# DRAM-to-DRAM copies cut into rows of 8192 bytes, and the last image ranked one turn earlier

**Profiler page.** The page is one execution under the profiler, slowest core; times in us unless marked ns, Lnnn a source line. Parts: engine busy times, 40 slices in busy tenths (PEclk is TensorE's granted clock), DMA queues, the critical chain, the costliest instruction groups (busy, mean ns, idle before and its releaser), DMA issues. The chain is left out here.

```text
span 258.6 us, 2465 instructions
## 1 busy us (share of the span) xinstructions
PE 156.3 (60%) x780; PEld 101.9 (39%) x780; DVE 145.1 (56%) x339; ACT 148.0 (57%) x195; POOL 80.6 (31%) x94
## 2 busy tenths in 40 slices
PE   0011313717648995989689598878958105776760
PEld 0010112514534743556374365548446005444430
DVE  3974889799498359777957965750481200030320
ACT  2870999987686598866967987432260002233310
POOL 0041463943810931580194128313000100060101
PEclk9999999999999998665775775676597755699997
DMA  7999999999989999999999999999999998879303
GB/s 263 425 429 426 428 428 410 404 400 438 468 341 469 392 388 444 412 411 427 440 406 403 431 456 351 340 355 341 384 352 367 348 381 346 340 220 427 150 41 162
DMA packets 7932, 95.98 MB, mean 371 GB/s; under 512 B 1136, under 2 KB 1136, under 8 KB 2160
## 3 DMA queue, kind: packets, MB, share of 16 engines
q1 hardware_dynamic: 5328, 76.96, 74.5%
q0 software_dynamic: 2592, 18.88, 18.8%
HBM read 86.39 MB, written 47.19 MB: 517 GB/s over the span
## 5 line engine op out<-in xcount | busy, mean ns | idle before, releaser
L318 ACT ACTIVATE junk<-x,neg_first 128x1536 uint8<-128x1536 f32 x48 | 75.1, 1566 | 16.9 <-DVE neg_first L409 7.8
L398 DVE TENSOR_REDUCE pooled<-x 128x96 f32<-128x1536 f32 x34 | 58.3, 1741 | 14.3 <-DMA x<-in_x 13.9
L492 DVE SCALAR_TENSOR_TENSOR sel<-pairs,coef,sel 128x1024 f32<-128x1024 f32 x18 | 22.7, 1280 | 60.3 <-PE pairs L648 60.2
L342 ACT ACTIVATE sel_t<-pairs,shift,rstd 128x1024 f32<-128x1024 f32 (+7 forms) x32 | 24.4, 829 | 42.0 <-PE pairs L617 42.0
L617 PE MATMUL pairs<-small,sel 128*128 128x128 f32 x144 | 27.2, 353 | 16.0 <-DMA sel<-in_patches,index 14.7
L286 POOL TENSOR_TENSOR sum<-x 128x768 f32<-128x768 f32 x14 | 25.4, 1811 | 34.4 <-issue 23.1
L617 PEld LDWEIGHTS pairs<-small,sel 128*128 128x128 f32 x144 | 23.4, 192 | 26.6 <-DMA sel<-in_patches,index 15.5
L451 DVE SCALAR_TENSOR_TENSOR beaten<-score,small,order 128x576 uint8<-128x576 f32 (+1 forms) x40 | 31.8, 814 | 0.3
L627 PE MATMUL hid<-sel_t,small 128*64 128x256 f32 x144 | 26.2, 529 | 6.4 <-ACT sel_t L342 6.4
L648 PE MATMUL pairs<-w,h 64*128 64x512 f32 x72 | 28.3, 877 | 0.0
L255 POOL DMA_INDIRECT sel<-in_patches,index x9 | 9.1, 1010 | 55.8 <-DMA out_x<-sel,index 45.0
(11 more groups left out here) (68 smaller groups left out, 183.7 us busy)
## 6 DMA issues: line engine op xcount, KB each, us to landing
out_x<-in_patches SPq DMA_DIRECT2D x24, 1536.0 KB, 61.1
x<-in_x SPq DMA_DIRECT2D x21, 1536.0 KB, 41.7
x<-in_x SPq DMA_DIRECT2D x6, 768.0 KB, 8.1
sel<-in_wide SPq DMA_DIRECT2D x1, 768.0 KB, 13.7
small<-in_small SPq DMA_DIRECT2D x1, 656.0 KB, 12.3
sel<-in_patches,index POOLq DMA_INDIRECT x9, 14.1
out_x<-sel,index POOLq DMA_INDIRECT x9, 9.6
```

The costliest lines, as they stand in the source:

```text
L318: nc.scalar.activation(junk[:, p % 2, :], X[n % SLOTS][:, p * PC_PIX:(p + 1) * PC_PIX], ACT.Square, bias=neg_first[:, n % 2:n % 2 + 1], ac ...
L342: done = nc.scalar.activation(sel_t[:, :, :, j, part].rearrange("c r i s -> c i r s"), pairs[:, j, :, :].rearrange("c i (r s) -> c i r s", ...
L398: nc.vector.tensor_reduce(pooled[:, n % 2, p * PC_P:(p + 1) * PC_P].rearrange("c (g w) -> c g w", w=GH), X[n % SLOTS][:, p * PC_PIX:(p + 1 ...
L492: nc.vector.scalar_tensor_tensor(out=v, in0=pairs[:, j], scalar=coef[:, m:m + 1], in1=v, op0=ALU.mult, op1=ALU.add).then_inc(refined, 1)
```

**Old kernel.**

| what | value |
|---|---|
| time, median of 3 runs (range) | 260.35 us (259.36 to 260.93) |
| profiled execution: time, span | 260.42 us, 258.6 us |
| granted TensorE clock, mean | 0.828 |
| busy: PE, DVE, ACT, POOL | 60%, 56%, 57%, 31% |
| moved by DMA | 95.98 MB in 7932 packets, mean 371 GB/s |
| q1 (loads, copies) | 76.96 MB, 5328 packets, 74.5% of 16 engines |
| q0 (gathers, scatters) | 18.88 MB, 2592 packets, 18.8% |

**Computes.**

```python
xn = group_norm(x)                        # x: (8, 128, 96, 96), 32 groups
pooled = mean of xn over 4x4 patches      # 576 patches in each image
scores = sigmoid(rw2 @ silu(bn(rw1 @ pooled)) + rbias2)
top_vals, top_idx = top_k(scores, 144)    # a quarter of the patches
sel = xn patches at top_idx               # 8 * 144 = 1152 patches
y = silu(bn(ew1 @ pixel_unshuffle(sel, 2)))
y = silu(bn(depthwise3x3(y)))
y = bn(ew2 @ y)
out = x + scatter(pixel_shuffle(y, 2) * top_vals)   # every other patch is x itself
```

**Change tried.** Two parts. The copies keep their bytes but are written as 192 rows of 8192 bytes, in an order that alternates between the two halves of a chunk, in place of one contiguous block. And for the last image alone, the order on the three engines is another: in turn 7 ScalarE makes the scores ahead of `hidden2`, TensorE transposes them ahead of `depthwise`, VectorE does `mean` first and does own scores, compares and places at the end of turn 7 ahead of `refine(4, 0)`. In turn 8 TensorE starts with `find(7)`.

```diff
@@ -216,7 +216,8 @@
 
             def copy_chunk(n, q):
                 r = slice(n * NP + q * CH_ROWS, n * NP + (q + 1) * CH_ROWS)
-                sp.dma_start(out[r, :], patches[r, :]).then_inc(copied[n][q], 16)
+                sp.dma_start(out[r, :].rearrange("(b a) w -> a b w", b=2),
+                             patches[r, :].rearrange("(b a) w -> a b w", b=2)).then_inc(copied[n][q], 16)
 
             for p in range(PIECES):
                 sp.dma_start(X[0][:, p * PC_PIX:(p + 1) * PC_PIX],
@@ -382,9 +383,11 @@
                     hidden1(m)
                 if n < B:
                     square(n, 4)
+                if a == B - 1:
+                    scores(a)
                 if 0 <= m:
                     hidden2(m)
-                if a < B:
+                if a < B - 1:
                     scores(a)
                 if n < B:
                     square(n, 5)
@@ -506,13 +509,15 @@
             nc.vector.tensor_reduce(sums[:, :], pooled[:, 0, :], AX.X, ALU.add).then_inc(sums_ready, 1)
             for t in range(B + EXPERT + 2):
                 a, n, r, m = t, t + 1, t - RANKED, t - EXPERT
-                ranks = 0 <= r < B
+                ranks = 0 <= r < B - 1
+                if a == B - 1:
+                    mean(a)
                 if m > 0:
                     refine(m - 1, 1)
                 if ranks:
                     own_scores(r)
                     compare(r, (0, 1))
-                if a < B:
+                if a < B - 1:
                     mean(a)
                 if t == 0:
                     pool_piece(1, 0)
@@ -551,13 +556,17 @@
                 if n < B:
                     pool_piece(n, DVE_PIECES[0])
                     pool_piece(n, DVE_PIECES[1])
-                if ranks:
+                if 0 <= r < B:
                     indices(r)
                 if n < B:
                     pool_piece(n, DVE_PIECES[2])
                 if n + 1 < B:
                     pool_piece(n + 1, 0)
                     first_mean(n + 1)
+                if a == B - 1:
+                    own_scores(a)
+                    compare(a, range(NRB))
+                    places(a)
                 if 0 <= m <= B:
                     refine(m, 0)
 
@@ -651,6 +660,8 @@
             pe.wait_ge(small_in, 16)
             for t in range(B + EXPERT + 1):
                 a, r, m = t, t - RANKED, t - EXPERT
+                if r == B - 1:
+                    find(r)
                 if 0 <= m:
                     turn(m, 0)
                 if a < B:
@@ -667,12 +678,14 @@
                     conv1(m)
                 if a < B:
                     logits(a)
-                if 0 <= r < B:
+                if 0 <= r < B - 1:
                     find(r)
+                if a == B - 1:
+                    own_scores(a)
                 if 0 <= m:
                     depthwise(m)
                     conv2(m, 0)
-                if a < B:
+                if a < B - 1:
                     own_scores(a)
                 if 0 <= m:
                     conv2(m, 1)
```

**Forecast.** It took DMA to bound the kernel up to about 226 us, with q0 behind the copies setting the end. 260.4 - 14.7 - 1.5 + 2 = 246, with the floor close 245 us; 8 in 10 between 239 and 252 us.

**After the run.** New time over old: 0.9544, so faster.

The kernel now takes 248.91 us (median of 10 runs, 247.66 to 250.18), against 260.98 us for the kernel before in the same set (259.27 to 266.58). The ratio is 0.9544, 95% interval 0.9505 to 0.9583: 4.6% faster. Executions more than 1.5% above the fastest of the same kernel, its slower state, are left out of the ratios. The profiled execution has a span of 246.2 us (258.6 before).

What follows compares the result with a forecast made beforehand.

Steps and rivals of the forecast that it cites:

- What set the end before: Queue q0 behind the copies: scatter issued at 179.85 us landed only by 226.81; TensorE's turn 9 waited 14.66 us.
- q0's shares: Engines alternating queues packet by packet: q0 gets about a seventh of the bytes beside 49 KB packets, half beside 8 KB.
- Landing in some 10 us, gather 8 near 196: On q0 after the change: gathers and scatters land in some 10 us, and gather 8 goes out near 196.
- Start of turn 9: On TensorE: turn 9 starts when turn 8 ends, near 201 us, 14.7 us earlier.
- The new order of the last image, 1 to 2 us: Last index a few us earlier, turn 8 saves 1 to 2 us; almost nothing with q0 as it was.
- The clock, a cost of 2 us: With idle stretches gone, turns 10 and 11 at the low clock cost some 2 us more.
- The floor of 241 us: DMA work packed without gaps ends at 258.6 - 17.6 = 241 us, unless the copies themselves become faster.
- The way to a slower time: 8 KB rows copying 15% less efficiently add 16 us, ending near 262 us; chance of slower by over 0.5%: 0.03.

**Why the prediction was right, and where its terms were off.**

It forecast 245 us (239 to 252) from 260.4; the kernel took 248.91 us. The main cause is the length of the copies' packets. q0 carries GpSimd's gathers and scatters, q1 the loads and copies, and the engines serve the two nearly packet by packet.

- **What set the end before: right.** It said that q0's gathers and scatters crawl behind the long copies and that TensorE's turn 9, which works on tile 6, starts late for it. With the short rows alone the kernel took 248.13 us (ratio 0.9572). With pieces of 49152 bytes in the same alternating order it took 259.38 us (0.9996). From the issue of the scatter near 180 us to the issue of the gather that waits for it, it was 47.0 us before and is 17.6 us after. Short rows in the last 13 copies alone gave 246.82 us (0.9496), so the gain is made where the copies run beside the last gathers and scatters. A sixth buffer, which let the last gathers go by 200 us with the long copies kept, gave 259.02 us (0.9988): the early issue is worth nothing while the queue stays slow.
- **q0's shares: right.** It said that, if an engine takes the two queues in turn packet by packet, q0 gets a seventh of the bytes beside 49 KB and half beside 8 KB. Between 185 and 199 us q0 and q1 moved 127 and 129 packets before, 191 and 202 with pieces of 24576 bytes, and 355 and 358 after. In bytes q0 got 0.92 of 5.10 MB (18%), 1.35 of 5.31 (25%) and 2.65 of 5.35 (50%). It was 18% and not the seventh (14%) because short packets take turns too: 4.18 MB are 85 packets of 49152 bytes, so 44 of q1's 129 were short ones. The Trainium skill ("DMA: Bandwidth & Descriptors", section "Queues, rings and completion order") says that each DMA engine goes round the queues that have work and changes over at the end of a packet. The traces agree: the packet counts of the two queues lie within 1% to 6% of each other, at all three lengths.
- **Landing in some 10 us, gather 8 near 196: near, but too short.** The scatter issued at 181.34 us held gather 8 until 198.89. q0 moved none of its bytes until 184.7 us, a start that the estimate left out. It cost nothing: turn 9 no longer waited for its gather.
- **Start of turn 9: right.** It said near 201 us, 14.7 us earlier; the trace has 201.64 us after 215.76, 14.1 us earlier.
- **The new order of the last image, 1 to 2 us: missed.** It was right that the order is worth almost nothing with the long copies: alone it gave 258.43 us (0.9968, interval 0.9928 to 1.0008). But adding it to the short rows gave nothing either (248.91 against 248.13 us). It brings the last index from 195.1 to 189.5 us. But turn 9 starts on TensorE at 201.64 us with it and at 201.92 without it, and in both the end waits for the last copy.
- **The clock, a cost of 2 us: missed, with the sign wrong.** It feared that turns without gaps would run at the lower clock. The granted clock was 0.77 of full speed between 180 and 200 us and 1.00, the 2.4 GHz level, from 200 to 226 us. Before, TensorE had waited 14.66 us and was granted 0.57 from 213 to 226 us, and turns 9 and 10 started 14.0 us apart; now it is 11.2, a gain of 2.8 us. So tile 8 was refined at 235.9 us after 252.8, 16.9 us earlier, more than the start of turn 9 had gained. The full clock is not sure to come with the gaps gone: with short rows in the last 13 copies alone the clock was 0.70 from 200 to 213 us and turn 9 took 13.5 us.
- **What took part of it back, and was left out of the sum.** The last copy lands at 237.2 us, and scatters 7 and 8 can only be issued then, at 238.02 and 239.29; before, q1's last bytes had moved by 224.4 us. The copies end later because q0's bytes are moved beside them: from 224 us on q0 still had 7.14 MB to move before, and after the last copy's landing it has 2.10 MB now. The 5.0 MB between them are an estimated 13 us at the 383 GB/s of 213 to 226 us, and the last copy landed 12.8 us later. From the end of the last refine to the issue of the last scatter it was 0.25 us and is now 3.4; from there to the end of the span 5.5 and now 6.9. So 3.1 + 1.4 = 4.5 us of the 16.9 go, and 12.4 us are left, which is the difference of the spans.
- **The total is near in part by luck.** The clock term was off by 4.8 us (2 us of cost forecast, 2.8 us of gain found), and the missing wait for the last copy, 4.5 us, went the other way.
- **The floor of 241 us: right in kind, too low as a goal.** After 226 us the DMA engines are idle for 0.34 x 14 + 0.27 x 6.2 = 6.4 us, and 246.2 - 6.4 = 239.8 us, nearly the same packed work as 241. It can't be packed wholly, as two scatters must follow the last copy.
- **The way to a slower time**, 8 KB rows copying worse from DRAM to DRAM, did not come: between 160 and 180 us, in the copies, the kernel moved 356 GB/s after and 349 before.

**What to carry to other kernels.**

When short urgent transfers run beside a backlog of bulk copies on another queue, look at the bytes of one packet on each side: bulk packets six times as long left the urgent queue 18% of the bytes here, and cutting them to the same length gave it half and cost no bandwidth. Count the packets of both queues in a stretch in which both have work: where the counts are equal, as here, the bytes go by packet length. A wait for a buffer in the chain of waits may only show a slow queue behind it: ask whether the transfer would land sooner if it were issued sooner. Bringing a result forward is worth nothing until the queue that carries it on is free.

**What the runs showed of the hardware that was not expected.**

- Short packets took turns as well as long ones. Between 185 and 199 us before, 44 of q1's 129 packets were short ones, and q0's 127 packets matched the whole count, not the 85 long ones.
- Issuing the last 14 copies held SyncE's queue for 80.16 us with short rows throughout, against 32.34 us before, and the longest time from issue to landing of a copy fell from 96.5 to 56.0 us. SyncE had no loads left to issue by then. The loads ahead of them were held too: the last one was issued by 111.7 us, against 98.9 before, and the gather near 161 us still went out at 161.57 us, against 161.39. The times of SyncE, in the timelines of before and after:

```profile
98.96 32.34 SPq L219 DMA_DIRECT2D out_x<-in_patches  x14
```

```profile
111.78 80.16 SPq L219 DMA_DIRECT2D out_x<-in_patches  x14
```

- With the copies' packets 6 times shorter, q1's packets took 78.1% of the engines' span after and 74.5% before: 0.781 x 246.2 = 192 us against 0.745 x 258.6 = 193 us. The cut into short rows cost the engines no time, loads and copies together.
